# Reordered projections, pieces staged in free weight space, the gate inside the attention, and the queries' bias as a column

## The edit

- Projections: in each group the inputs are turned before the keys are projected, and ScalarE and VectorE take the inputs ahead of the keys. The slopes of the attention's bias move from VectorE to GpSimd. The queries' bias is no longer a matmul with a row of ones, but a column that ScalarE and VectorE add as they split the queries. Some loads change places.
- Pieces: pieces 18 to 27 are loaded, once the attention no longer needs the space, into places of `W` where later pieces go. The split of the last four pieces moves into the first four expert tiles, which are unrolled.
- Gate: the matmuls of the gate of tokens 0 to 11 and the addition of the gate's bias run inside the attention; the ranks come after step 2 of the shared expert instead of step 5.
- Shared expert: the up-projections run three steps ahead instead of two, and the payloads of the scatter and the conversions go to other steps.

```diff
-HIGHS_AT = (9, 10, 12, 13, 15, 16, 18, 19, 21, 22, 24, 25, 27, 28, 30, 31)
-LOWS_AT = (10, 11, 13, 14, 16, 17, 19, 20, 22, 23, 25, 26, 28, 29, 31, 32)
-ROWS_AT = (10, 11, 12, 13, 14, 15, 16, 18, 19, 20, 21, 22)
+HIGHS_AT = (6, 9, 11, 13, 15, 17, 19, 20, 21, 22, 23, 25, 27, 29)
+LOWS_AT = (7, 10, 12, 14, 16, 18, 20, 21, 22, 23, 24, 26, 28, 30)
+ROWS_AT = (6, 7, 8, 10, 11, 12, 13, 14, 15, 16, 18, 19, 20, 21)
+FAR_PAIRS = range(9, 14)
-RANKS_AT = 5
+AHEAD = 3
+RANKS_AT = 2
...
+        def stage_at(m):
+            if m // 2 in FAR_PAIRS:
+                at = (m // 2 + 2) * 2 * DC * HID + m % 2 * 2 * HID
+                return W[:, at:at + 2 * HID].bitcast(fp32)
+            return stage[:, m % 2 * HID:(m % 2 + 1) * HID]
...
             # SyncE
-            load_pieces(NOW, NOW + 6)
+            load_pieces(NOW, NOW + 2)
+            sp.wait_ge(s_ps, R * B)
+            for m in range(18, 20):
+                load_far(m)
+            sp.wait_ge(pv, R * B)
+            for m in range(20, 26):
+                load_far(m)
+            sp.wait_ge(y_ps, B)
+            for m in range(26, 28):
+                load_far(m)
+            load_pieces(28, 30)
             store_group(0)
-            load_pieces(NOW + 6, NOW + 11)
             store_group(1)
-            load_pieces(NOW + 11, PIECES - 4)
+            load_pieces(30, 32)
...
             # GpSimd
             split_difference(0)
             split_difference(1)
+            deviation4(3)
+            slopes()
...
             # ScalarE
-                nc.scalar.activation(q_at(0, o)[:, g * T4:(g + 1) * T4], bank[4 + o][:], ACT.Copy).then_inc(q_hi, 1)
+                nc.scalar.activation(q_at(0, o)[:, g * T4:(g + 1) * T4], bank[4 + o][:], ACT.Identity,
+                                     bias=bqs[:, o:o + 1]).then_inc(q_hi, 1)
...
+                if first(j, 4):
+                    piece_high((PIECES - 4 + j) // 2, j % 2)
...
             # VectorE
             for g in range(Q4):
+                for c in range(DC):
+                    inputs_low(g, c)
...
                 for o in range(DC):
                     keys_low(g, o)
-                for c in range(DC):
-                    inputs_low(g, c)
...
-                    slopes()
                     weight_low(3, 3)
...
+                if first(j, 4):
+                    vector_low(PIECES - 4 + j)
...
             # TensorE
-                    mm(bank[4 + o][:].rearrange("p (s t) -> p s t", t=T), brows[:, o * P:(o + 1) * P], ones4, False, True).then_inc(q_ps, 1)
+                    ins.then_inc(q_ps, 1)
...
             for g in range(1, Q4):
+                turn_inputs(g)
                 project_keys(g)
-                turn_inputs(g)
                 project_values(g)
...
+                if u % 2 == 1 and b >= 4:
+                    gate(b - 4, b - 3)
                 turn_probs(2 * u)
...
             shared_up(0)
-            shared_up(1)
             turn_o(B - 1)
             turn2(B - 3)
-            gate(0, EARLY_TOKENS)
+            shared_up(1)
+            project_o(B - 1)
+            turn2(B - 2)
+            for m in range(2, AHEAD):
+                shared_up(m)
             for m in range(HC * GROUPS):
-                if m + 2 < HC * GROUPS:
-                    shared_up(m + 2)
+                if m + AHEAD < HC * GROUPS:
+                    shared_up(m + AHEAD)
+                if m == 0:
+                    turn2(B - 1)
...
                 shared_down(m)
-                last_tokens(m)
+                if m == 0:
+                    pe.wait_ge(x1_ready, B)
+                    gate(EARLY_TOKENS, B)
+                if m == RANKS_AT:
+                    ranks()
```

More of the change, by code:

```diff
@@ L71 @@
 K_GW = K_B1 + E * HC
-K_N = K_GW + DC * E
+K_BQ = K_GW + DC * E
+K_N = K_BQ + DC
 V_AP, V_AN, V_GAMMA, V_DELTA, V_GX, V_GF = 0, H, 2 * H, 2 * H + 1, 2 * H + 2, 2 * H + 3
@@ L301, in tiles @@
         def tiles(eng, body, late=None):
-            body(0, 0, 2)
-            body(1, 1, 2)
-            with eng.Fori(1, LATE_TILES // 2) as i:
+            for j in range(4):
+                body(j, j % 2, 2)
+            with eng.Fori(2, LATE_TILES // 2) as i:
                 body(2 * i, 0, 2)
@@ L328, in piece_converted, with piece_loaded @@
                 eng.wait_ge(converted, m + 1 - (len(VECTOR_PIECES) if m > VECTOR_PIECES[0] else 0))
+        def piece_loaded(eng, m):
+            i = m // 2
+            if i in FAR_PAIRS:
+                eng.wait_ge(ld_far[m - 2 * FAR_PAIRS[0]], 16)
+            else:
+                n = i if i < FAR_PAIRS[0] else i - len(FAR_PAIRS)
+                eng.wait_ge(ld_st[m % 2], 16 * n + 16)
         def piece_at(i, k):
@@ L475, in _ @@
             sp.dma_start(b2f, b2.to_broadcast([P, E * D])).then_inc(ld_b2, 16)
-            with sp.Fori(2, TILES // 2) as i:
+            load_piece(PIECES // 2 - 1, 0)
+            load_tile(4, 0)
+            load_piece(PIECES // 2 - 1, 1)
+            load_tile(5, 1)
+            with sp.Fori(3, TILES // 2) as i:
                 load_tile(2 * i, 0)
@@ L523, in deviation2, with slopes @@
                 nc.gpsimd.tensor_scalar(nmr2[:, b:b + 1], nmr2[:, b:b + 1], -1.0, None, ALU.mult).then_inc(ln2_rstd, 1)
+            def slopes():
+                pool.wait_ge(ld_row, 16)
+                link(nc.gpsimd.tensor_scalar(apn[:, 0, :], row[:, V_AP:V_AP + H], cst[:, C_POS:C_POS + 1], row[:, V_DELTA:V_DELTA + 1],
+                                             ALU.mult, ALU.mult))
+                link(nc.gpsimd.tensor_scalar(apn[:, 1, :], row[:, V_AN:V_AN + H], cst[:, C_NEG:C_NEG + 1], row[:, V_DELTA:V_DELTA + 1],
+                                             ALU.mult, ALU.mult))
+                link(nc.gpsimd.tensor_tensor(apn[:, 0, :], apn[:, 0, :], apn[:, 1, :], ALU.add))
+                link(nc.gpsimd.tensor_copy(aph[:], apn[:, 0, :]))
+                link(nc.gpsimd.tensor_tensor(apn[:, 1, :], apn[:, 0, :], aph[:], ALU.subtract))
+                link(nc.gpsimd.tensor_scalar(apn[:, 1, :], apn[:, 1, :], cst[:, C_LOW:C_LOW + 1], None, ALU.mult))
+                link(nc.gpsimd.tensor_scalar(apn[:, 0, :], aph[:], cst[:, C_TOP:C_TOP + 1], None, ALU.mult))
+                link(nc.gpsimd.tensor_tensor(apn[:, 0, :], apn[:, 0, :], apn[:, 1, :], ALU.add))
+                for r in range(R):
+                    for c in range(DC):
+                        ins = nc.gpsimd.tensor_tensor(
+                            cab[:, (r * HR + 2 * c) * KB:(r * HR + 2 * c + 2) * KB].rearrange("p (e k) -> p e k", k=KB),
+                            cst[:, C_I32:C_I32 + KB].rearrange("p (o k) -> p o k", o=1).to_broadcast([P, 2, KB]),
+                            apn[:, 0, 8 * c + 2 * r:8 * c + 2 * r + 2].rearrange("p (e o) -> p e o", o=1).to_broadcast([P, 2, KB]),
+                            ALU.mult)
+                ins.then_inc(slope_ready, 1)
             def clip(b):
@@ L728, in _ @@
             act.wait_ge(ld_row, 16)
-            nc.scalar.activation(tgx[:], row[:, V_GX:V_GX + 1], ACT.Tanh).then_inc(setup_act, 1)
+            nc.scalar.activation(tgx[:, 0:1], row[:, V_GX:V_GX + 1], ACT.Tanh).then_inc(setup_act, 1)
             nc.scalar.activation(tgf[:], row[:, V_GF:V_GF + 1], ACT.Tanh).then_inc(setup_act, 1)
-            weight_high(0)
             norm4(0)
-            act.wait_ge(ld_cst, 16)
             for g in range(Q4):
+                for c in range(DC):
+                    inputs_high(g, c)
+                if g == 0:
+                    weight_high(0)
+                    act.wait_ge(ld_cst, 16)
                 for o in range(DC):
                     keys_high(g, o)
-                for c in range(DC):
-                    inputs_high(g, c)
+                if g < Q4 - 1:
+                    norm4(g + 1)
                 if g == 0:
@@ L744, in _ @@
                     context_high(g + 2)
-                if g + 1 < Q4:
-                    norm4(g + 1)
+                if g == Q4 - 1:
+                    exponent(0)
+                    exponent(1)
+                for o in range(DC):
+                    queries_high(g, o)
                 if g >= 1:
@@ L752, in _ @@
                     weight_high(3)
[L753 to L757, removed]
             act.wait_ge(ld_col, 16)
@@ L843, in body @@
                     high_tile(j + 2, par)
+                if first(j):
+                    for k in range(4):
+                        act.wait_ge(dispatched[k], 16 * TOPK * B // 4)
+                if first(j, 4):
+                    piece_high((PIECES - 4 + j) // 2, j % 2)
             act.wait_ge(out_written[2], 16)
@@ L865, in stats1, with statistics4 @@
                 nc.vector.bn_aggr(mv1[:, b, :], st6[:, b, :]).then_inc(ln1_stat, 1)
+            def statistics4(g):
+                for b in range(4 * g, 4 * g + 4):
+                    stats1(b)
+                at = slice(4 * g, 4 * g + 4)
+                dve.wait_ge(ln1_stat, 4 * g + 4)
```

(126 more changed lines are left out.)

147 lines of the change are left out of this document (64 added, 83 removed).

## What the kernel has to compute

```python
n = layernorm(x)                                   # x: (16, 128, 256)
Q = n @ Wq.T + bq;  K = ctx @ Wk.T + bk;  V = ctx @ Wv.T + bv
D = clip(frac[:, None, :] - frac[:, :, None], -0.2, 0.2)
attn = gamma * (Q @ K.T) / 4 + delta * (alpha_pos * max(D, 0) + alpha_neg * min(D, 0))   # per head
x = x + tanh(g_xattn) * (softmax(attn) @ V @ Wo.T + bo)
n = layernorm(x)
logits = n @ gate_w + gate_b                       # 8 experts, the best 2 of each token, softmax of the two
routed = sum over e of combine[:, e] * (gelu(n @ w1[e] + b1[e]) @ w2[e] + b2[e])
shared = gelu(n @ ws1 + bs1) @ ws2 + bs2           # hidden size 1024
out = x + tanh(g_ffn) * (routed + shared)
```

## Where the time went without the edit

| | before |
|---|---|
| median of 3 runs | 540.45 us (539.53 to 541.78) |
| the profiled execution, its own time | 539.68 us |
| its span in the trace | 537.9 us |
| mean granted TensorE clock | 0.971 |
| TensorE busy | 477.4 us (89%) |
| VectorE busy | 371.0 us (69%) |
| ScalarE busy | 323.9 us (60%) |
| GpSimd busy | 243.1 us (45%) |
| TensorE's share of the chain that ended last | 50% |

### Profiler output for the unedited kernel

How to read it: one execution, slowest core, us unless ns; L and a number is a source line. 1 busy time by engine, 2 the same in 40 slices (tenths; PEclk the granted TensorE clock), 3 DMA queues, 4 the chain that set the end, 5 groups by cost and what they waited for, 6 DMA issues and landing times.

```text
span 537.9 us, 17410 instructions
## 1 busy us (share of the span) xinstructions
PE 477.4 (89%) x6358; PEld 398.1 (74%) x6359; DVE 371.0 (69%) x888; ACT 323.9 (60%) x889; POOL 243.1 (45%) x271
## 2 busy tenths in 40 slices
PE   3699689989989989978789799999999999999990
PEld 1356468868778867655455589999999999999980
DVE  5776579878889973597775677666666666666750
ACT  3697288997989988754564754535444444535430
POOL 4747555886855657357671002323223232323231
PEclk9899699998999999999999899999999999999996
DMA  8702225553565322227767443232323222232211
GB/s 259 258 22 78 80 70 149 157 188 116 157 188 176 117 76 80 79 95 207 214 202 158 150 148 50 47 51 39 59 41 57 40 51 46 39 58 39 40 21 20
DMA packets 48548, 55.45 MB, mean 103 GB/s; under 512 B 17138, under 2 KB 39666, under 8 KB 48372
## 3 DMA queue, kind: packets, MB, share of 16 engines
q1 hardware_dynamic: 41348, 45.44, 28.8%
q0 software_dynamic: 7152, 9.34, 9.6%
HBM read 35.95 MB, written 18.82 MB: 102 GB/s over the span
## 4 chain that ended last, share of the span: by engine, by line
PE 50%; ACT 12%; DVE 10%; DMA 10%; POOL 8%; issue 6%; SPq 1%; DVEq 0%; ACTq 0%; POOLq 0%
PE bank L1239 45%; ACT W L682 6%; DMA stage<-wts 3%; PE bank L1338 3%; DMA W<-d_dram 3%; DMA xres<-x 2%; DVE hsplit L1051 2%; POOL W L551 2%; PE bank L1522 2%; POOL xs_dram L606 1%; DVE W L1158 1%; DMA xs_dram<-W,place 1%; ACT W L688 1%; DMA xres<-xs_dram 1%; ACT hbuf L801 1%
## 5 line engine op out<-in xcount | busy, mean ns | idle before, releaser
L836 ACT ACTIVATE hbuf<-bank,b1t 128x128 f32<-128x128 f32 x312 | 88.8, 368 | 113.6 <-PE bank L1239 112.4
L620 POOL DMA_INDIRECT out<-xres,idu x39 | 60.8, 1560 | 184.2 <-DVE xres L1213 170.7
L1239 PE MATMUL bank<-W,xT 128*128 (+1 forms) x1704 | 136.6, 249 | 0.0
L1239 PE MATMUL bank<-xres,W 128*128 128x128 bf16 (+1 forms) x1920 | 125.6, 225 | 5.2 <-DVE xres L884 4.8
L1239 PEld LDWEIGHTS bank<-xres,W 128*128 (+1 forms) x1920 | 112.1, 98 | 14.8 <-issue 8.6
L1239 PEld LDWEIGHTS bank<-W,xT 128*128 128x128 bf16 (+1 forms) x1704 | 113.9, 97 | 12.0
L682 ACT ACTIVATE W<-bank,mx 128x128 f32<-128x128 f32 x256 | 69.4, 394 | 6.7 <-DVE mx L902 6.7
L1239 PE MATMUL bank<-W 128*128 128x17 bf16 (+2 forms) x1376 | 59.1, 188 | 9.6 <-DVE xres L884 4.5
L1239 PE MATMUL bank<-W,hsplit 128*128 128x256 bf16 x432 | 54.6, 276 | 13.4 <-DVE hsplit L1051 11.9
L1239 PEld LDWEIGHTS bank<-W 128*128 128x128 bf16 x1376 | 51.0, 98 | 16.5 <-DVE xres L884 4.8
L1239 PEld LDWEIGHTS bank<-W,hsplit 128*128 128x128 bf16 x432 | 41.7, 99 | 27.9 <-DVE hsplit L1051 18.1
(11 more groups left out here) (144 smaller groups left out, 588.4 us busy)
## 6 DMA issues: line engine op xcount, KB each, us to landing
stage<-wts SPq DMA_DIRECT2D x36, 512.0 KB
xres<-xs_dram SPq DMA_DIRECT2D x39, 128.0 KB, 2.1
xs_dram<-hbuf SPq DMA_DIRECT2D x6, 774.0 KB, 6.4
W<-d_dram SPq DMA_DIRECT2D x32, 128.0 KB, 3.6
W<-ctxT SPq DMA_DIRECT2D x4, 512.0 KB, 8.2
xres<-x SPq DMA_DIRECT2D x4, 512.0 KB, 9.7
d_dram<-W SPq DMA_DIRECT2D x16, 128.0 KB, 2.1
out<-xres SPq DMA_DIRECT2D x4, 512.0 KB, 4.0
```

What stands on the lines that cost most here:

```text
L620: nc.gpsimd.indirect_dma_start(out, bass.IndirectOffsetOnAxis(idu[:, par, t:t + 1], axis=0), ysb[par][t], None, compute_op=ALU.add).then_i ...
L836: ins = nc.scalar.activation(hbuf[:, q, c * TR:(c + 1) * TR], bank[UPS * par + q][:, c * TR:(c + 1) * TR], ACT.Gelu, bias=b1t[:, par, UC * ...
L1239: return nc.tensor.matmul(o, a, b, start=start, stop=stop, **kw)
```

## Measured

Change in run time: -2.6%.

The kernel now takes 526.72 us (median of 4 runs, 523.43 to 528.79) against 540.31 us of the kernel before in the same comparison: a ratio of 0.974, 95% interval 0.9684 to 0.9796. The profiled execution took 527.46 us; its span is 525.5 us.

A forecast was written before the change was run, and what follows sets the result against it. The prediction took TensorE to bound the kernel, with the change acting on three stages ahead of the tiles where it still waits. Sum: 540.5 - 7 + 1 - 12 + 3 = 525.5 us, range 518 to 535.

The forecast's parts named there:

- The shared expert: Shared expert's stage: 8 of 11.9 us waits for VectorE's splits, 1.5 us slow matmuls and 2.55 us gates go; -12 us.
- the 3 us of new stalls: Shared expert: the last tokens' chain and earlier ranks stand sooner in TensorE's order, adding 3 us of stalls.
- the step ahead: Shared expert: three tiles of up-projection ahead, named with early staging and moved conversions for 8 of 11.9 us of waits.
- The projections: Before the first scores: wait of 4.5 us, slow matmuls and bias matmuls go; of 8.7 us, 7 counted.
- the slow matmuls: Projections: matmuls at half pace behind the wait before the first scores should go, about 2.5 us.
- a slower outcome: Whole kernel: GpSimd's slopes delay differences, gate and ranks stall TensorE, late pieces hold first tiles; about 546 us, slower 0.06.
- The queries' bias: Projections: eight bias matmuls of the queries at 0.22 us each go, 1.7 us.
- The attention: Attention: twelve tokens' gates, 2.55 us of TensorE, and twelve VectorE additions move in; TensorE has gaps, so +1 us.
- The tiles: Expert tiles: stay as they are; four conversions fit into the idle time of ScalarE and VectorE.

## Afterwards

### Why the prediction was right, and where it was not

The total was right, 525.5 us predicted and 526.72 us measured, but as a sum of terms that missed in both directions; that it came so close is luck.

**The main cause.** The kernel became 2.6% faster mainly because ScalarE no longer waits for expert weights in the shared expert's stage, with its later work, VectorE's splits and TensorE held up behind it. That stage fell from 108.33 to 92.18 us, and TensorE's idle time in it from 13.6 to 2.6 us, while ScalarE's waits for weight pieces fell from 26.5 to 1.1 us. The largest part is the move of the last four pieces into the first expert tiles: with them alone put back into the stage, it took 104.80 instead of 92.18 us and the kernel 537.95 us, 0.9948 of the time before. The early staging of ten pieces adds about 3 us (95.15 us with that alone undone). With both undone the stage took 107.29 us, so that 15.1 of the 16.1 us were gone. The up-projections one step further ahead add nothing that shows (90.87 us with that alone undone). Two parts are not in this account: the gates took 2.55 us of TensorE's work out of the stage, and one wait of 2.81 us had stood behind VectorE's own payloads and sums, which the change puts at other steps. With the pieces' conversions back at the steps of before as well, the stage took 116.55 us, more than before.

**The shared expert, predicted -12 and +3 us: measured -16.1 us.** The prediction said that TensorE's waits for VectorE's splits came first from the scatter of the rows and then from late pieces, and that most of them would go. That was right. The sizes were off on both sides. All 11.9 us of waits for the splits went, not 8. And the 3 us of new stalls, expected from the last tokens' chain and the earlier ranks standing sooner in TensorE's order, came to one wait of 0.63 us. The prediction also gave the step ahead a share of the gain, which no run shows.

**The projections, predicted -7 us: measured -1.1 us to the first turned probabilities.** This step failed. It said that with the slopes on GpSimd and the inputs first the 4.48 us wait before the first scores would go, with the slow matmuls behind it, and it took off 1.7 of 8.7 us for late loads and late slopes. That the slopes might delay the differences it named only as part of a slower outcome, and this happened. The wait stayed, at 4.95 us. Not the slopes themselves were late, but what stands behind them on GpSimd: the change puts the last group's deviations, for whose input GpSimd waited 3.09 us, and the slopes, 4.5 us, ahead of the clips of the differences. The clips of sequences 2 and 3 moved from about 38.5 to 42.4 us in the kernel before to 48.2 to 52.6 us. ScalarE copies these differences ahead of the last inputs and now waited 2.75 and 1.50 us for them, so that the inputs, the keys and with them the scores came late as before. With the clips put ahead of both the wait went, the first probabilities were turned 4.8 us earlier, and the kernel took 517.69 us, 9.0 us less; where the gain beyond the 4.8 us lies is not shown. The clock follows: in the changed kernel TensorE stood idle for 4.95 us and then had a granted clock of 0.55 for 9.09 us, which is the lower level, 1.2 GHz, for most of it; with the clips first there was no wait, the clock was 1.00 (2.4 GHz) and the same work took 5.85 us. The difference is 3.2 us, for which the prediction had about 2.5. The Trainium skill, "TensorE: Matmul & The Clock Gate", section "Part 1: The HAM clock gate", says that the clock has these two levels and that activity releases the lower one; these traces agree, with 0.55 after the wait and 1.00 without it.

**The queries' bias, predicted -1.7 us within that.** The eight matmuls are gone, and TensorE reached the end of the projections' last values at 53.06 instead of 54.25 us, but the wait that follows ends by other engines, so hardly any of it reached the scores.

**The attention, predicted +1 us for the gates: measured +4.3 us, and not from the gates.** The step looked at what was put into TensorE's and VectorE's lists and missed a reordering in ScalarE's: the copy of sequence 4's differences now stands behind the first exponentials and the last queries. GpSimd waited 10.60 us for it, so that its next conversion began at 71.74 us, against 58.73 us in the kernel before, SyncE held the load of the next differences behind that conversion, and TensorE waited 4.50 us. With that one copy moved forward TensorE's longest wait for the differences was 1.4 us and the attention took 129.91 us, less than the 131.30 us of the kernel before although the gates are in it. So the gates fit into gaps.

**The tiles, predicted unchanged: +0.5 us.** Four conversions fit beside the tiles' work, as predicted: ScalarE is busy for 102.84 of 230.59 us there. With the early staging undone the tiles took 233.63 us, with one wait of 2.2 us for the rows of an early tile.

What stays open: how the 12.6 us of the last four pieces divide between their loads, which wait for the end of the scatter, and the eight other conversions that stood one to three steps sooner in that run; and why conversions at their old steps cost 9.3 us more on top (116.55 against 107.29 us). That stores stand ahead of the loads in SyncE's order there is read from the timeline, and was not tried by itself. Nor was the new place of VectorE's payloads and sums, or the clips' delay by the deviations apart from that by the slopes.

### What to carry to other kernels

When TensorE waits for VectorE, follow the wait back one engine at a time: here the reason was a ScalarE that stood in its own list behind a load, so more look-ahead for TensorE was worth nothing that showed, and taking the late conversions out of the list was worth most. Work whose input cannot arrive in a stage belongs in a later stage with idle time on that engine. And a reordering is costed by what stands behind the moved item in every list it touches, not only by the item: slopes of 4.5 us with the deviations ahead of them, and one copy of 0.4 us, cost more here than twelve gates.

### What the runs showed of the hardware that was not expected

Moved into the attention, twelve gates of 8 matmuls each and twelve small additions in an attention in which ScalarE is busy for 118.62 of 135.62 us cost no time that the runs show: with one copy put earlier, the attention took 129.91 us with them and 131.30 us before the change without them. And the clock's price was larger than the idle time's share suggests: the stretch behind the 4.95 us wait took 9.09 us at a granted clock of 0.55. With the clips first and no such wait, the same work took 5.85 us at 1.00. By these two traces that wait cost 4.95 + 3.2 us.
